# The 1 MB load of a batch's activations, moved behind two small weight loads in a queue of transfers

**Profiler page.** The page is one execution under the profiler, slowest core; times in us unless marked ns, Lnnn a source line. Parts: engine busy times, 40 slices in busy tenths (PEclk is TensorE's granted clock), DMA queues, the critical chain, the costliest instruction groups (busy, mean ns, idle before and its releaser), DMA issues. The chain is left out here.

```text
span 4531.0 us, 93023 instructions
## 1 busy us (share of the span) xinstructions
PE 4297.6 (95%) x30676; PEld 3229.5 (71%) x30676; DVE 3523.2 (78%) x8064; ACT 2981.9 (66%) x6124; POOL 2987.7 (66%) x8711
## 2 busy tenths in 40 slices
PE   5899999999999999999999999999999999998898
PEld 2577777777777777777777777777777777776444
DVE  6688888888888888878888788878888888885554
ACT  3577777777777767766777767766777767774111
POOL 1677777777777777777777777777777777774000
PEclk7899999999999999999999999999999999999899
DMA  4222222222222222222222222222232222210200
GB/s 133 56 65 60 67 67 46 67 59 68 67 57 65 60 67 59 55 71 64 67 67 55 64 63 59 62 68 60 67 75 47 69 58 69 64 36 20 71 14 19
DMA packets 592240, 275.17 MB, mean 61 GB/s; under 512 B 464400, under 2 KB 548880, under 8 KB 582544
## 3 DMA queue, kind: packets, MB, share of 16 engines
q1 hardware_dynamic: 591040, 266.62, 23.9%
q0 software_dynamic: 720, 2.62, 0.3%
HBM read 221.84 MB, written 47.28 MB: 59 GB/s over the span
## 5 line engine op out<-in xcount | busy, mean ns | idle before, releaser
L714 DVE SCALAR_TENSOR_TENSOR CV<-pp,CW,CV 128x1023 f32<-128x1023 f32 (+2 forms) x768 | 980.3, 1276 | 33.1 <-ACT CV L1076 21.8
L339 PE MATMUL pp<-A,W 128*128 128x512 f32 x2048 | 970.4, 602 | 30.1 <-DVE CV L714 18.8
L1373 POOL TENSOR_TENSOR UL<-UL,TM 128x126 f32<-128x126 f32 (+22 forms) x1984 | 743.4, 375 | 155.4
L1370 POOL TENSOR_TENSOR TM<-UL,XL 128x126 f32<-128x126 f32 (+22 forms) x1984 | 708.5, 357 | 147.2 <-issue 12.6
L339 PEld LDWEIGHTS pp<-A,W 128*128 128x128 f32 x2048 | 377.7, 193 | 338.8 <-issue 307.2
L1172 ACT ACTIVATE QE<-qa,TAB 128x128 f32<-128x128 f32 x1024 | 318.2, 362 | 407.9 <-PE qa L468 407.8
L834 DVE SCALAR_TENSOR_TENSOR St<-St,TAB,kv 128x128 f32<-128x128 f32 x1024 | 309.0, 343 | 325.0 <-PE kv L487 317.2
L1183 ACT ACTIVATE VS<-qa,EB 128x128 f32<-128x128 f32 x1024 | 319.1, 364 | 300.5 <-PE qa L478 294.7
L510 PE MATMUL emit<-Wz,A 128*128 128x256 f32 x2048 | 492.0, 383 | 4.3 <-DVE A L885 4.1
L531 PE MATMUL emit<-Wo,NTr 128*128 128x256 f32 x2048 | 493.7, 384 | 1.3 <-ACT NTr L1216 1.3
L1076 ACT ACTIVATE CV<-pp,CW 128x1024 f32<-128x1024 f32 x256 | 285.0, 1113 | 231.2 <-PE pp L339 231.2
(11 more groups left out here) (220 smaller groups left out, 9242.3 us busy)
## 6 DMA issues: line engine op xcount, KB each, us to landing
GB<-gcd SPq DMA_DIRECT2D x64, 1024.0 KB, 4.9
W<-wqkv SPq DMA_DIRECT2D x256, 128.0 KB, 3.7
XL<-xb SPq DMA_DIRECT2D x128, 256.0 KB, 3.9
UL<-c_u SPq DMA_DIRECT2D x64, 256.0 KB, 2.9
xb<-X SPq DMA_DIRECT2D x512, 32.0 KB, 1.7
Wz<-wz SPq DMA_DIRECT2D x64, 256.0 KB, 2.8
ub<-UL SPq DMA_DIRECT2D x128, 128.0 KB, 2.9
N<-ub SPq DMA_DIRECT2D x256, 64.0 KB, 2.3
```

The source lines that it names most:

```text
L339: ins = t.matmul(bk.pp[:, 512 * h:512 * h + 512], m.W[:, c, k, :], m.xnT[:, w // KH % 2, c, 512 * h:512 * h + 512], start=c == 0, stop=c == 1)
L714: v.scalar_tensor_tensor(m.CV[:, t, d:S], bk.pp[:, 0:S - d], m.CW[:, w % KH, t, 3 - d:4 - d], m.CV[:, t, d:S], ALU.mult, ALU.add).then_inc ...
L1370: gp.tensor_tensor(m.TM[:, 0:a, 0:b], m.UL[:, 0:a, k:k + 1].to_broadcast([128, a, b]), m.XL[:, k, k + 1:32].unsqueeze(1).to_broadcast([128 ...
L1373: gp.tensor_tensor(m.UL[:, 0:a, k + 1:32], m.UL[:, 0:a, k + 1:32], m.TM[:, 0:a, 0:b], ALU.subtract).then_inc(s["sub"], 1)
```

**Timings so far.**

| what | value |
|---|---|
| time, median of 3 runs | 4530.6 us (4528.2 to 4533.37) |
| profiled execution | 4533.44 us, its span 4531.0 us |
| TensorE busy | 4297.6 us, 95% |
| VectorE / ScalarE / GpSimd busy | 78% / 66% / 66% |
| mean granted TensorE clock | 0.985 of full speed |
| W<-wqkv, 128 KB, 256 issues | 3.7 us from issue to landing (median) |
| Wo<-wo, 256 KB, 64 issues | 3.8 us |
| A<-xnd (the activations), 1024 KB, 2 issues | 7.1 us |
| GB<-gcd (decay rows), 1024 KB, 64 issues | 4.9 us |

**Task.**

```python
mixed = jnp.einsum('bsh,ch->bsc', x, W_qkv)      # the projection "pj"
z = jnp.einsum('bsh,vh->bsv', x, W_z)            # the gate projection "z"
...
conv = sum((xp[:, k:k + Ss, :] * conv_w[:, k] for k in range(KCONV)))
mixed = jax.nn.silu(conv)
q, k, v = jnp.split(mixed, [KEY_DIM, 2 * KEY_DIM], axis=-1)
...
def step(St, inp):                               # a scan over chunks
    ...
    v_new = u_i - jnp.einsum('bhid,bhdv->bhiv', kcd_i, St)
    out_i = inter + jnp.einsum('bhij,bhjv->bhiv', attn, v_new)
    ...
normed = core * jax.lax.rsqrt(var + EPS) * norm_w * jax.nn.silu(zr)
return jnp.einsum('bsv,hv->bsh', normed.reshape(Bs, Ss, VAL_DIM), W_out)   # "op"
```

**Modification.** In the loop of SyncE the call of `ldx` moves from in front of `ldo` (output weights of unit u + 1) and `ldw(u + 3, 0)` (tile 0 of the projection's weights) to behind them. Both of these have waits of their own, and a wait holds all that is issued behind it. What `ldx` waits for, and every other engine's work, stays the same.

```diff
@@ -316,9 +316,9 @@
             xl(u + 2)
             ldw(u + 3, 2)
             ldw(u + 3, 3)
-            ldx(u + 4)
             ldo(u + 1)
             ldw(u + 3, 0)
+            ldx(u + 4)
         sp.wait_ge(s["dwd"], 16 * KH)
         sp.wait_ge(s["doa"], 32)
```

**Predicted.** TensorE, busy 95% of the span, was taken to bound the unit loop. Stalls and slow matmuls summed to 6.3 + 3.1 = 9.4 us; a whole-unit count gave 8.1, so 8 us came off: 4522.5 us, range 4518 to 4530.

**After the run.** Run time stayed within half a per cent, down by 0.15%.

| | before | after |
|---|---|---|
| time, median of 22 runs each | 4531.06 us | 4523.47 us |
| ratio after / before, 95% interval | | 0.9985 (0.9979 to 0.9992) |
| profiled execution, its span | 4531.0 us | 4523.2 us |
| TensorE busy | 4297.6 us | 4291.0 us |
| mean granted TensorE clock | 0.985 | 0.985 |

The kernel became 7.6 us faster by the medians; the ratio gives 6.8 us, and as microseconds of 4531 its interval is 3.6 to 9.5 us.

A forecast was written before the change was run, and what follows sets the result against it.

The forecast's parts named there:

- Within 0.2%: Forecast outcome for the whole kernel's time, chance 0.61, against 0.36 for faster (below 4521.5 us) and 0.03 for slower.
- The sum: TensorE at the projection reading W in two units: stalls 6.3 us plus slow matmuls 3.1 us, together 9.4 us.
- A rest of the stop in the first iteration: At the first unit's projection, W has 3.9 us and the median load lands in 3.7; some tenths may stay.
- slow projection halves: Projection halves after the stops take 2.57, 2.61 and 3.60 us against 1.88 undisturbed, together 3.1 us.
- A comparison of 24 units with 24 others: Whole units: 1515.0 us without such a load, 1523.1 us holding both; 8.1 us of cost reaches the end.
- The delay of the activations: Activations are first read about two units later, over 100 us for a 7 us load; their delay is free.
- the strongest way to the other side: W and megabyte share transfer engines, tables also come later for TensorE; stops stay, 4532 us; no separate chance given.
- the later tables: Next unit's tables stay behind the megabyte as now; in the contrary case they come later for a TensorE arriving sooner.

**Why the prediction was right.**

The main cause of the gain: the 1 MB load no longer stands in front of the 128 KB of W that TensorE is about to read. In the two iterations that fetch a batch, W took 6.2 and 7.7 us from issue to landing and takes 3.8 and 3.6 us now; TensorE's two stops of 2.99 and 3.32 us are gone, and with them the lower clock behind each. That stretch of work went from 11.08 and 11.34 us to 6.14 us. With only the output weights moved ahead of the megabyte the kernel kept its time (ratio 1.0, 0.9991 to 1.0009); with only W moved ahead it took 4518.0 us against 4528.43 us (an order that also puts W ahead of the output weights in 59 other iterations, so not all of these 10.4 us need be the megabyte's).

- **The time.** Forecast 4522.5 us, range 4518 to 4530; measured 4523.47 us. The gain forecast was 8 us; 7.6 us came (interval 3.6 to 9.5 us). "Within 0.2%" had the highest chance, and the ratio is 0.9985, though its interval reaches past that bound.
- **The stops.** The sum took both as wholly removed, 6.3 us. Right: TensorE's waits for W fell from 10.3 to 4.3 us over the whole span, and none is left at either place.
- **A rest of the stop in the first iteration.** It was left possible, since W would have about 3.9 us and needs 3.7. The forecast had two figures here that do not fit each other: W "1.1 us earlier", which is 1992.7 us, and "issued at about 1993.2", which is 0.6 us earlier. It went out at 1992.85 us, 0.9 us earlier, landed 3.8 us later and was wanted 4.2 us after its issue, so no stop was left. The margin was 0.4 us, about as thin as was said.
- **The clock.** The sum had 3.1 us for slow projection halves. In the first iteration the matmuls between the halves slowed as well (four of them 1.06 us where 0.61 is usual), which it left out; from one state update to the next the two places gave 4.94 + 5.20 = 10.1 us, not 9.4. The Trainium skill, "TensorE: Matmul & The Clock Gate", section "HAM oscillation — how this bites in real kernels", describes a wait for a transfer after which the next matmuls start cold; by that rule a stop costs more than its length. The trace of the kernel before agrees, with a granted clock of 0.70 and 0.57 behind the stops; the run with half a megabyte in front, whose stops were 1.70 and 0.99 us, shows 1.00 behind both, and with a megabyte in front of W in every unit the clock fell behind 24 of 61 stops.
- **How much reaches the end.** A comparison of 24 units with 24 others gave 8.1 us in place of 9.4, and the forecast took that. This step was weak, and that its 8.1 lies near the timed 7.6 is in part luck. The 24 units without such a load took 1515.0 us before, 1516.7 us after, and 1512.2, 1516.1, 1513.8 and 1513.7 us in four other orders of the same loads, a spread of 4.5 us. Part of that is the yardstick, SyncE's issues: by the starts of TensorE's projections, 24 such units took 1513.3 us before and 1513.6 us after (unit 4 to unit 28). From the first to the last matmul that reads W the traced execution gained 11.0 us, somewhat more than the 10.1 us of the two places; behind the last it lost 3.3 us (451.9 to 455.2 us, and 449.8 to 453.1 us in the four other orders), where nothing was moved. That is one execution of each kernel. Whether the 2.5 us between 10.1 and the timed 7.6 always lies there, and why, is open.
- **Nothing new behind the megabyte.** The delay of the activations was called free, and the strongest way to the other side was that W and the megabyte, issued half a microsecond apart, would share the transfer engines so that W stays late. It did not: W landed in 3.8 and 3.6 us, where the median W load takes 3.7. With the load moved to the middle of the iteration W took 2.9 and 3.5 us, and the work around the projection was the same to 0.01 us. The two units behind the megabyte took 63.07 and 62.90 us, where 62.9 to 63.1 us is usual, so the later tables cost 0.2 us at most.
- **Why order decides.** Half a megabyte in front made W land in 5.2 and 5.4 us, the whole in 6.2 and 7.7 us, none in 3.8 and 3.6 us. "DMA: Bandwidth & Descriptors" of the Trainium skill, section "Queues, rings and completion order", says that each transfer engine takes the descriptors of one ring in order; these landing times agree, and so does the megabyte right behind W that did not slow it.

**What to carry to other kernels.**

In a queue of transfers in one order, look for the big load that goes out just in front of a small one that is wanted at once; the big one, wanted 100 us later, belongs behind it. A place that looks idle can cost too: in the middle of the iteration the same load made its neighbours' transfers take 4.8 us in place of 2.3 and cost TensorE 1.4 us each time. A load issued in 2 of 64 iterations vanishes in a median (W's is 3.7 us before and after): look at the iterations in which it acts. Such an event is sized best between the same two instructions around it, here 11.08 against 6.14 us; whole stretches between two issues of SyncE scattered by 4.5 us.

**What the runs showed of the hardware.**

- A stop of TensorE costs more than itself when the granted clock falls behind it. Stops of 0.99 and 1.70 us left it at 1.00 and cost little more than their own length (7.40 - 6.14 = 1.26 us and 8.10 - 6.14 = 1.96 us). Stops of 2.99 and 3.32 us cost 4.94 and 5.20 us; one of 2.03 us, with the output weights alone in front, already cost 10.11 - 6.14 = 3.97 us.
- The length of the stop alone does not say whether the clock falls. Of the 61 stops in the loop with a megabyte in front in every unit, it fell behind none of the 18 of up to 1.95 us, behind 13 of the 32 of 2.01 to 2.94 us, and behind all 11 of 2.98 us and more. One of 2.94 us left it at 1.00 and the projection half behind it took 1.98 us; one of 2.01 us was followed by 0.66 and 2.69 us. What else decides is not shown.
- One and the same stop has no fixed price either: 2.76 us, in the other iteration of the kernel with the output weights alone in front, cost 12.22 - 6.14 = 6.08 us, more than 3.32 us did in the kernel before.
- With a megabyte in front in every unit the stops average 2.3 us and the units grow by 3.1 us.
